# Joining the half sums in the store to the scratch, mirrored weights added by DMA, hot tables on ScalarE's queue

### What is the reference?

```python
def ref(sparse, dense, tables, Wz, Wpi, Wpo, ...):        # B = 2048, F = 32, V = 6250, E = 64, D1 = 256
    emb = tables[arange(F)[None, :], sparse]              # 2048 x 32 rows of 64
    Lz = einsum('bfe,dfe->bd', emb, Wz) + bz
    inner = einsum('bie,bje->bij', emb, emb)              # the gram of a sample's 32 rows
    Lp_inner = einsum('bij,dij->bd', inner, Wpi) + bpi
    s = emb.sum(axis=1)                                   # the sum of a sample's 32 rows
    Lp_outer = einsum('bij,dij->bd', s[:, :, None] * s[:, None, :], Wpo) + bpo
    L1 = Lz + Lp_inner + Lp_outer + B1
    h = tanh(concatenate([L1, dense], axis=1) @ W1 + b1)
    h = tanh(h @ W2 + b2)
    return (h @ W3 + b3)[:, 0]
```

### Which lines change?

The product of the half sums with `stack` is gone from TensorE. Four stores now write the two halves of `s_half` to the scratch, each twice, so that the scratch holds the joined sums doubled; a load brings them back to `s_twice`, ScalarE copies that to PSUM late in the step, and the loads of the rotated sums stand behind the stores on ScalarE's queue, ahead of ScalarE's copies of the grams. GpSimd adds the mirrored weights by two accumulating DMAs, between its gathers for the first and the second tile. The hot tables are loaded by ScalarE's queue, and the row numbers of SyncE's later fetches are worked out in the first step instead of ahead of it.

```diff
+        STORES = 4
+        def store_halves(queue):
+            for copy in range(2):
+                for h in range(2):
+                    dst = bass.AP(tensor=s_dram.tensor, offset=copy * E * TB + h * HB, ap=[[TB, E], [1, HB]])
+                    queue.dma_start(dst, s_half[h * E:(h + 1) * E, :]).then_inc(s_stored, DMA_INC)
...
         # SyncE
-            sp.dma_start(stack_sb[:], stack).then_inc(id_loaded, DMA_INC)
-            for n in range(NH):
-                sp.dma_start(hot_raw[:, n], hot_t[:, n].rearrange("p (a n) -> p a n", n=HC)).then_inc(
-                    hot_loaded, DMA_INC)
-            sp.dma_start(wpo_mirror, wpo_b).then_inc(wpo_loaded, DMA_INC)
...
-            sp.wait_ge(s_ready, NT)
-            sp.dma_start(s_dram, s_twice[:]).then_inc(s_stored, DMA_INC)
-            sp.wait_ge(s_stored, NT * DMA_INC)
+            sp.wait_ge(half_ready, NT)
+            store_halves(sp)
+            sp.wait_ge(s_stored, NT * STORES * DMA_INC)
+            sp.dma_start(s_twice[:], s_dram).then_inc(sums_loaded, DMA_INC)
...
         # GpSimd
+                if t == 1:
+                    pool.wait_ge(wpo_loaded, DMA_INC)
+                    for lo in range(0, NR - 1, (NR - 1) // 2):
+                        part = slice(lo, lo + (NR - 1) // 2)
+                        nc.gpsimd.dma_start(wpo_sb[:, part, :], wpo_b[:, part, :],
+                                            accum_op=ALU.add).then_inc(wpo_summed, DMA_INC)
...
         # TensorE
-                sum_halves(b)
                 grams(b, before, 0)
...
-                if first:
-                    pe.wait_ge(wpo_summed, SUM_STEPS)
                 transposes(t, parity, use, 0)
...
         # VectorE, first step
-                    if first:
-                        add_mirror(2 * g - 2, 2 * g)
                     gram_lo(b, g)
...
         # ScalarE
+            def store_sums(t):
+                act.wait_ge(half_ready, t + 1)
+                store_halves(act)
+            def sums_to_psum(t):
+                act.wait_ge(sums_loaded, (t + 1) * DMA_INC)
+                nc.scalar.copy(ps_s, s_twice[:]).then_inc(s_in_psum, 1)
...
             def load_rotated(t):
-                act.wait_ge(s_stored, (t + 1) * DMA_INC)
+                act.wait_ge(s_stored, (t + 1) * STORES * DMA_INC)
+                act.dma_start(s_twice[:], s_dram).then_inc(sums_loaded, DMA_INC)
...
             def step(t, parity, first=False):
-                sums_to_sbuf(b)
                 store_sums(b)
+                load_rotated(b)
                 gram_hi(b, 0)
-                if not first:
-                    load_rotated(b)
                 for g in range(1, NQ):
-                    if first:
-                        mirror_to_psum(2 * g - 2, 2 * g)
                     if not first and g == NQ - 1:
                         tanh1(x)
                     gram_hi(b, g)
+                sums_to_psum(b)
...
+            for n in range(NH):
+                act.dma_start(hot_raw[:, n], hot_t[:, n].rearrange("p (a n) -> p a n", n=HC)).then_inc(
+                    hot_loaded, DMA_INC)
```

More of the change, by code:

```diff
@@ L23, in build_rec @@
 def build_rec(nc, sparse_t, sparse_sp, dense_t, tables, wz_t, wpi_t, wpo_a, wpo_b, w1, w2, w3,
-              bias_cols, b3, ident, stack, hot_t, quot_no, rest_no, out):
+              bias_cols, b3, ident, hot_t, quot_no, rest_no, out):
     F, V, E = tables.shape
@@ L65, in build_rec @@
         id_sb = sb("id_sb", [P, P])
-        stack_sb = sb("stack_sb", [P, 2, P])
         wz_sb = sb("wz_sb", [P, FH, D1])
@@ L114, in build_rec @@
         pairs = rot_pairs[:, 1]
-        wpo_mirror = rot_pairs[:].rearrange("p a c n -> p (a c n)").rearrange("p (c n) -> p c n", n=D1)
         EXACT = 2
@@ L136, in build_rec @@
         l1_out = ps_l1[:, 0:DH, :].rearrange("p d n -> p (d n)")
-        ps_sum = [ps_mlp, ps_t]
-        SUM_STEPS = (NR - 1) // 2
         HOT_TMP = [bank[:].rearrange("p c n -> p (c n)")[:, 0:HC] for bank in (ps_l1, ps_mlp, s_bank)]
@@ L173, in build_rec @@
         wpo_summed = sem("wpo_summed")
-        mirror_in_psum = sem("mirror_in_psum")
         gathered = [[sem(f"gathered{b}{j}") for j in range(NQ)] for b in range(2)]
@@ L180, in build_rec @@
         half_ready = sem("half_ready")
-        s_summed = sem("s_summed")
+        s_in_psum = sem("s_in_psum")
         gram_done = sem("gram_done")
@@ L185, in build_rec @@
         inner_done = sem("inner_done")
-        s_ready = sem("s_ready")
         s_stored = sem("s_stored")
         rot_loaded = sem("rot_loaded")
+        sums_loaded = sem("sums_loaded")
         round_loaded = [sem(f"round_loaded{r}") for r in range(len(ROUNDS))]
@@ L295, in transposes @@
                 mm.then_inc(transposed, 1)
[L297 to L302, removed]
             def grams(t, parity, g):
@@ L452, in step @@
                 transposes(t, parity, use, 3)
-            pe.wait_ge(id_loaded, 2 * DMA_INC)
+            pe.wait_ge(id_loaded, DMA_INC)
             spread_quotients(0)
@@ L470, in _ @@
             step(1, 1, 1, first=True)
+            pe.wait_ge(wpo_summed, 2 * DMA_INC)
             with pe.Fori(0, NT // 2 - 2) as u:
@@ L481, in _ @@
             grams(t, parity, 0)
-            sum_halves(t)
             grams(t, parity, 1)
@@ L566, in split_pieces @@
                     take_mid(i - 2)
[L568 to L574, removed]
             def divide_hot():
@@ L653, in sum_quarters @@
                 if not (isinstance(t, int) and t == 0):
-                    dve.wait_ge(s_summed, t)
+                    dve.wait_ge(s_stored, t * STORES * DMA_INC)
                 nc.vector.reduce_sum(s_half[:], s_part[:].rearrange("p j b -> p b j"),
@@ L663, in form_pairs @@
                 dve.wait_ge(rot_loaded, (t * 2 + 2) * DMA_INC)
+                dve.wait_ge(s_in_psum, t + 1)
                 nc.vector.tensor_tensor(pairs[:, 0:NR - 1, :], s_rot[:, 0:NR - 1, :],
@@ L669, in form_last_pairs @@
             def form_last_pairs():
+                dve.wait_ge(sums_loaded, NT * DMA_INC)
                 for r, (lo, hi) in enumerate(ROUNDS):
@@ L673, in form_last_pairs @@
                     mm = nc.vector.tensor_tensor(pairs[:, lo:whole, :], s_rot[:, lo:whole, :],
-                                                 ps_s.unsqueeze(1).to_broadcast([P, whole - lo, TB]), ALU.mult)
+                                                 s_twice[:].unsqueeze(1).to_broadcast([P, whole - lo, TB]), ALU.mult)
                     if hi == NR:
-                        mm = nc.vector.tensor_tensor(pairs[0:E, NR - 1, :], s_rot[0:E, NR - 1, :], ps_s[0:E, :],
+                        mm = nc.vector.tensor_tensor(pairs[0:E, NR - 1, :], s_rot[0:E, NR - 1, :], s_twice[0:E, :],
                                                      ALU.mult)
@@ L700, in step @@
                 for g in range(1, NQ):
-                    if first:
-                        add_mirror(2 * g - 2, 2 * g)
                     gram_lo(b, g)
-                if first:
-                    add_mirror(2 * NQ - 2, SUM_STEPS)
                 quarter_in(t, parity, 0)
@@ L715, in step @@
                     form_pairs(b)
+                    number_sp_rows(P, SPN, 4)
                 if last:
@@ L735, in _ @@
             mark_hot(1)
-            number_sp_rows(P, SPN, 4)
             take_high(0)
@@ L808, in split_pieces @@
                     mid_part(i - 2)
[L810 to L819, removed]
             def gram_hi(t, g):
@@ L834, in bias_upper_l1 @@
                                      bias=l1_bias[:, 1:2]).then_inc(upper_l1_ready, 1)
-            def store_sums(t):
-                act.wait_ge(s_ready, t + 1)
-                act.dma_start(s_dram, s_twice[:]).then_inc(s_stored, DMA_INC)
             def load_rotated(t):
-                act.wait_ge(s_stored, (t + 1) * DMA_INC)
+                act.wait_ge(s_stored, (t + 1) * STORES * DMA_INC)
+                act.dma_start(s_twice[:], s_dram).then_inc(sums_loaded, DMA_INC)
                 for h in range(2):
@@ L885, in step @@
                     spread_quarter(t, parity, j)
-            act.wait_ge(id_loaded, 2 * DMA_INC)
+            for n in range(NH):
+                act.dma_start(hot_raw[:, n], hot_t[:, n].rearrange("p (a n) -> p a n", n=HC)).then_inc(
+                    hot_loaded, DMA_INC)
+            act.wait_ge(id_loaded, DMA_INC)
             nc.scalar.activation(tanh_warm[:], id_sb[:, 0:1], ACT.Tanh).then_inc(y_ready, 1)
@@ L915, in _ @@
             gram_hi(t, 0)
-            sums_to_sbuf(t)
             tanh2(t - 1)
@@ L978 @@
         "bias_cols": bias_cols, "b3": a["b3"], "ident": np.eye(P, dtype=np.float32),
-        "stack": np.kron(np.eye(2), np.tile(np.eye(E), (1, 2))).astype(np.float32).reshape(P, 2, P),
         "hot_t": hot, "quot_no": quot_no, "rest_no": rest_no,
```

### What did one profiled run look like?

How to read it: one execution, slowest core, us unless ns; L and a number is a source line. 1 busy time by engine, 2 the same in 40 slices (tenths; PEclk the granted TensorE clock), 3 DMA queues, 4 the chain that set the end, 5 groups by cost and what they waited for, 6 DMA issues and landing times.

```text
span 640.2 us, 13739 instructions
## 1 busy us (share of the span) xinstructions
PE 599.7 (94%) x3684; PEld 458.8 (72%) x3684; DVE 395.4 (62%) x913; ACT 351.0 (55%) x889; POOL 446.4 (70%) x476
## 2 busy tenths in 40 slices
PE   1785689999999999999999999999999999999997
PEld 1344558788787868778787878778786877868875
DVE  6876765658475656658475665748475665847370
ACT  0686634557374645647364645737464554737561
POOL 6777777777777777777777777777777777777000
PEclk9996899999999999999999999999999999999998
DMA  7963555547363745637373633637373553636030
GB/s 240 404 168 33 65 57 62 67 37 91 29 98 27 98 29 59 68 31 95 28 99 27 95 32 36 90 27 99 27 99 27 71 57 31 95 28 100 6 73 1
DMA packets 56512, 46.54 MB, mean 73 GB/s; under 512 B 11364, under 2 KB 48116, under 8 KB 55669
## 3 DMA queue, kind: packets, MB, share of 16 engines
q0 software_dynamic: 15104, 15.50, 29.5%
q10 hardware_dynamic: 34320, 17.21, 15.4%
q1 hardware_dynamic: 7030, 13.27, 6.1%
HBM read 44.88 MB, written 1.06 MB: 72 GB/s over the span
## 4 chain that ended last, share of the span: by engine, by line
PE 83%; SPq 11%; issue 3%; ACT 2%; DMA 0%; DVE 0%
PE ps_l L342 19%; PE ps_l L322 17%; PE ps_g L376 16%; PE ps_g L315 9%; PE ps_l L330 8%; SPq L242 6%; PE ps_t L293 4%; PE ps_mlp L401 3%; PE ps_mlp L398 2%; SPq L237 2%; SPq L231 2%; ACT gram L507 1%; PE s_bank L300 1%; PE ps_mlp L408 1%; PE ps_mlp L351 1%
## 5 line engine op out<-in xcount | busy, mean ns | idle before, releaser
L275 POOL DMA_INDIRECT emb<-tables,base_and_raw x472 | 446.2, 945 | 146.8 <-issue 142.8
L786 ACT COPY xg<-linT 64x256 f32<-64x256 f32 x256 | 162.5, 635 | 135.9 <-DVE linT L644 132.9
L507 DVE COPY gram<-ps_g 32x64 f32<-32x64 f32 x512 | 136.5, 267 | 42.8 <-PE ps_g L315 36.2
L507 ACT COPY gram<-ps_g 32x64 f32<-32x64 f32 x512 | 137.8, 269 | 33.1 <-PE ps_g L315 18.9
L322 PE MATMUL ps_l<-wz_sb,linT 128*128 128x256 f32 x512 | 125.3, 388 | 0.0
L342 PE MATMUL ps_l<-wpo_sb,rot_pairs 128*128 128x256 f32 (+1 forms) x544 | 124.9, 386 | 0.0
L376 PE MATMUL ps_g<-hot_tab,one_hot 128*128 128x448 bf16 x588 | 115.8, 353 | 0.0
L342 PEld LDWEIGHTS ps_l<-wpo_sb,rot_pairs 128*128 128x128 f32 (+1 forms) x544 | 102.3, 192 | 18.0 <-issue 5.3
L322 PEld LDWEIGHTS ps_l<-wz_sb,linT 128*128 128x128 f32 x512 | 93.2, 192 | 15.4 <-issue 3.4
L376 PEld LDWEIGHTS ps_g<-hot_tab,one_hot 128*128 128x128 bf16 x588 | 57.5, 98 | 50.8
L648 DVE TENSOR_REDUCE s_part<-xg 128x64 f32<-128x512 f32 x64 | 43.6, 681 | 56.8 <-ACT xg L786 56.7
(11 more groups left out here) (83 smaller groups left out, 327.9 us busy)
## 6 DMA issues: line engine op xcount, KB each, us to landing
emb<-tables SPq DMA_DIRECT2D x1024, 0.2 KB
rot_pairs<-s_scratch ACTq DMA_DIRECT2D x15, 544.0 KB
rot_pairs<-s_scratch ACTq DMA_DIRECT2D x15, 512.0 KB
emb<-tables,base_and_raw POOLq DMA_INDIRECT x472, 3.3
hot_raw<-hot_t SPq DMA_DIRECT2D x2, 1568.0 KB, 12.6
wpo_sb<-wpo_a SPq DMA_DIRECT2D x1, 2176.0 KB, 27.1
rot_pairs<-wpo_b SPq DMA_DIRECT2D x1, 2176.0 KB, 32.2
wz_sb<-wz_t SPq DMA_DIRECT2D x1, 2048.0 KB, 19.7
```

Source lines behind the costliest of these rows:

```text
L275: nc.gpsimd.indirect_dma_start(out=emb[:, parity, c, :], out_offset=None, in_=rows, in_offset=bass.IndirectOffsetOnAxis(ap=row_of[:, t * F ...
L507: last = copy(dst, src)
L786: last = nc.scalar.copy(xg[g * E:(g + 1) * E, parity, :, f0:f0 + KQ], src.rearrange("p k b -> p b k"))
```

### What were the times without the change?

| what | value |
|---|---|
| time, median of three | 639.6 us |
| profiled execution: its time, its span | 642.01 us, 640.2 us |
| TensorE (matmul) busy | 599.7 us, 94% |
| GpSimd busy, with 142.8 us of issue gaps beside | 446.2 us in 472 gathers |
| VectorE, ScalarE busy | 395.4 us, 351.0 us |
| chain that ended last | PE 83%, SyncE's queue 11%, issue 3%, ACT 2% |
| a steady step, TensorE busy in all of it | 36.43 us |
| first gather issued | at 3.57 us |
| hot tables land, first matmul on them | 19.5 us, 19.58 us |
| SyncE waits in issuing a weight load | 9.76 us, from 10.64 us on |
| SyncE fetches the first row, the last of that tile arrives | at 25.33 us, at about 92.2 us |
| last tile: store of the sums issued, first load after it | at 613.89 us, at 615.47 us |

### Faster or slower?

The edit cost 13.0% of the run time.

The changed kernel takes 723.8 us, the median of four runs (721.45 to 726.74), against 639.95 us for the kernel before beside it: 1.1304 times as long, 95% interval 1.1276 to 1.1331. It is slower by 84 us.

What follows compares the result with a forecast made beforehand. TensorE and GpSimd's gathers were both taken as limits, with GpSimd capping the gain: some 6 us plus 0.7 in the tail, less about 4 for GpSimd's added work, nearly 3 saved, so 637.0 us, range 632.5 to 641.5.

Steps and rivals of the forecast that it cites:

- the term for that wait: Steady steps: TensorE's third group of grams waits 0.5 to 1 us a step for ScalarE, taking most of the gain back.
- the 15 us that TensorE was to gain: Whole kernel: half sums removed, about 11 us over 16 tiles, and head waits gone; TensorE alone could end some 15 us earlier.
- GpSimd's cap: End of kernel: the last tile's gathers let only some 6 us be won before TensorE waits for them.
- 6.7 us less about 4: The sum: some 6 us under the cap plus 0.7 us of half sums in the tail, less about 4; nearly 3 saved.
- The price put on GpSimd there: GpSimd's stream: accumulating DMAs cost perhaps 2 to 5 us of issue; the first gather may start up to 1 us later.
- The way to a slower kernel that was named: Accumulating DMAs hold GpSimd 10 us or more, moving later gathers and the end to about 643 us; slower at all: 0.18.
- The waits in the head: Head: the 5.0 us wait for VectorE's mirrored weights and most half-sum waits go; the 2.0 us row-fetch wait doesn't grow.

Runs made afterwards that it cites:

- the reordered kernel: The changed kernel with the loads of the joined and rotated sums moved behind ScalarE's first group of gram copies; 641.47 us, 1.0022 of the kernel before.

### Why was the prediction wrong?

The forecast was a gain of near 3 us, to 637.0 us; the kernel became 84 us slower, 723.8 against 639.95.

**The main cause** is an order on ScalarE's instruction stream. The wait for the stores of the sums, and the loads that follow it, stand ahead of ScalarE's copies of the first group of grams. In a profiled step ScalarE began these copies 5.0 us after VectorE began the other half of the same group (359.84 against 354.84), TensorE's third group of grams needs the PSUM room that these copies free, and TensorE stood 3.5 us. With the loads moved behind the first gram copies, and nothing else changed, the kernel took 641.5 us. With that order alone put into the kernel before, it took 666.7 us instead of 640.3.

**The step that failed** is the term for that wait. The prediction saw it: "I estimate that TensorE's third group of grams waits 0.5 to 1 us a step for it". Over 14 steps that made 7 to 14 us, less than the 15 us that TensorE was to gain, and the sum went by GpSimd's cap alone, 6.7 us less about 4. It measured 2.0 to 4.0 us a step, 43 us in 14 steps, before the clock. It was mis-sized three times.
- The stores: it took the tail's single store of 64 KB, 1.58 us from issue to first load. The changed kernel issues four of 16 KB, and from the first issue to the first load passed 4.95 us (352.93 to 357.88): 1.89 us up to the start of the last issue, and 3.06 us from there to the load that waits for it.
- The loads: three of them cost 1.75 us more of ScalarE's time before its first copy.
- The clock wasn't in the sum at all. Behind the gap of 3.51 us the granted clock was 0.52 for 10.55 us (0.51 to 0.68 behind the others), so the gap was paid about twice. Filling it with matmuls that nothing reads, so that the grams started no earlier but TensorE wasn't idle, brought the kernel to 678.3 us at a clock of 1.00 from 300 to 600 us.

A step took 36.43 us before; 42.77 us after, as a mean of four; 39.11 us with the gap filled; and 36.92 us, late in the kernel, with the loads moved. The 84 us are thus some 45 us of clock (723.8 to 678.3), some 37 us for the stand (678.3 to 641.5) and the 1.5 us or so by which the reordered kernel is above the one before. The split between the first two is rough, by some 4 us, as the filling ends a little later than ScalarE's copies. By the steps the stand alone is larger: 39.11 less 35.77 us (36.43 without the 0.66 us of half sums) is 3.3 us, or 47 us in 14 steps. Part of that is hidden in the reordered kernel, because there GpSimd holds the later steps at 36.92 us and not TensorE at 35.77.

The Trainium skill states in "DMA: Bandwidth & Descriptors", section "Anatomy of one DMA", that DMA engines don't wait on semaphores; the sequencer that issues the transfer does. The trace agrees: the wait stands in ScalarE's own stream, which executes nothing for 8.38 us ahead of a copy that needs none of these transfers. The Trainium skill states in "Advanced Engine Details and Errata", section "Clock Domains", that TensorE's clock is gated to 1.2 GHz when idle; here the traces agree for the long gaps, 0.52 behind 3.51 us of idleness and 1.00 where that time was filled; with the order alone put into the kernel before, gaps of 1.49 and 1.69 us were followed by a fall and gaps of 1.84 and 2.07 us were not.

**That TensorE's saving would be capped by GpSimd** held, in the kernel with the loads moved: 91% of its chain are gathers and issue gaps, and it took 641.5 us with the half sums joined by the store as well as by TensorE. The price put on GpSimd there, "less about 4", was too low: the last gather began 6.9 us later than before, 599.42 against 592.54. The first gather began 3.0 us later (6.58 against 3.57), as the row numbers landed later; the two accumulating DMAs took 1.9 us, and the rest, some 2 us, is gathers 4 ns longer each in the mean. That the hot tables, now issued at the same time, hold up the row numbers is likely but not shown by itself: the first gather began at 6.3 to 6.6 us in all five kernels that load them by ScalarE's queue and at 3.6 to 3.7 in the two that don't, but no run moves the tables alone. So even without the order the change would have gained nothing: 1.0022 of before, interval 1.0008 to 1.0036.

**The way to a slower kernel that was named**, GpSimd held 10 us or more by its accumulating DMAs, fell: 1.92 us for both, and the next gather began 0.30 us behind them. The waits in the head did go as forecast, 5.0 us for the mirrored weights among them, but in the first two steps TensorE met the same new wait, for 5.8 and 3.4 us.

### What carries over to other kernels?

Before moving a wait for a transfer up an engine's stream, read what stands behind it in that stream and who waits for that: a copy that frees PSUM room turns the latency of a store into a stand of TensorE. Where a change makes TensorE stand for some us in each step, price the lower clock behind it as well, here about as much again as the gap. And where two engines are both nearly full, a saving on one is worth no more than the slack of the other, less what the change puts on it.

### What did the runs show of the hardware?

- In the changed kernel a gap of 2.0 to 4.0 us in each steady step was followed by 7 to 11 us at a mean clock of 0.51 to 0.68. With the order alone put into the kernel before, gaps of 0.9 to 1.3 us left it at 1.00; of the longer ones, those of 1.49 and 1.69 us were followed by a fall (0.64 and 0.67 at the lowest of the stretches read), those of 1.84 and 2.07 us were not (1.00).
- The lower clock did not come from the burst of transfers: with the same transfers in the reordered kernel (0.85 of the DMA engines busy, 0.76 in the changed kernel) TensorE ran at 1.00.
- The smaller stores were not cheaper to issue: each of the four, 16 KB, took 0.62 us of ScalarE's queue, in the median, the one of 64 KB 0.34 us. They differ in shape as well as in size.
- With the hot tables issued by another queue at the same time, the 32 KB of row numbers took 4.7 us to land, not 1.8, and the gathers began 2.9 us later. That the one causes the other is not shown by itself.
- Two accumulating DMAs of 1 MB each into SBUF took GpSimd 1.92 us to issue.
